# Mamba block with feed-forward: dt products of two channel blocks at a time, in the upper and lower rows of the array

## The edit

The two token halves of `dbl` now lie one above the other: tokens 0 to 255 in partitions 0 to 47, tokens 256 to 511 in partitions 64 to 111. `xproj` already left them so in PSUM; one copy of 128 x 256 takes them out, where two copies of 48 x 256 were made. `w_x` is padded with zeros to 64 columns and the dt weights are loaded twice, to rows 0 and 64. The dt products of blocks 0 and 1 are done together, and then those of 2 and 3: for each block and each token half a product of 64 rows and 256 columns, the lower half's in the lower rows of the array, each token half to a bank of its own. So the two banks of the ring hold two blocks, and `add_bias` reads half of each bank. `left` now waits, for either bank, until both blocks of the pair have been read. Both products of the first pair stand at (6, 3), where ("dt", 1) stood at (7, 2).

```diff
--- before.py
+++ after.py
@@ -52,7 +52,7 @@
     (1, 3): [("z", 0)], (2, 1): [("xi", 3), ("turn", 3)], (2, 3): [("sum", 0), ("z", 1), ("out", 0)],
     (3, 1): [("sum", 1)], (3, 3): [("z", 2)], (4, 1): [("z", 3)], (4, 2): [("out", 1)], (4, 3): [("sum", 2)],
     (5, 1): [("xproj", 0), ("sum", 3)], (5, 3): [("turn", 0)], (6, 1): [("sum", 4)],
-    (6, 2): [("x1T", 0), ("x1T", 1)], (6, 3): [("dt", 0)], (7, 1): [("sum", 5)], (7, 2): [("dt", 1)],
+    (6, 2): [("x1T", 0), ("x1T", 1)], (6, 3): [("dt", 0), ("dt", 1)], (7, 1): [("sum", 5)],
     (7, 3): [("gate", 0)], (8, 1): [("sum", 6), ("dt", 2), ("dt", 3)], (8, 2): [("gate", 1)],
     (8, 3): [("gate", 2), ("up", 0)], (9, 0): [("up", 1)], (9, 1): [("sum", 7)], (9, 3): [("up", 2)],
     (10, 1): [("gate", 3), ("turn", 1), ("sum", 8)], (10, 3): [("gate", 4)], (11, 1): [("up", 3)],
@@ -208,7 +208,7 @@
 
 
         w_in = sb("w_in", [P, DH, 2 * DI])
-        w_x = sb("w_x", [P, CB, R + 2 * N])
+        w_x = sb("w_x", [P, CB, P // 2])
         w_dt = sb("w_dt", [P, DI])
         w_out = sb("w_out", [P, CB, DM])
         w_g = sb("w_g", [P, DH, HD])
@@ -237,7 +237,7 @@
         b_all = sb("b_all", [P, N, T])
         c_col = sb("c_col", [P, 4, N])
         diag_c = sb("diag_c", [P, 4, N, TS])
-        dbl = sb("dbl", [P, T])
+        dbl = sb("dbl", [P, T // 2])
         drive = sb("drive", [P, 4, 2, T])
         h = sb("h", [P, HS, T + LAPS, 4])
         hT = sb("hT", [P, HTS, T])
@@ -253,7 +253,8 @@
 
         tp = [pb(f"tp{i}") for i in range(2)]
         yb = pb("yb")
-        ring = [pb(f"ring{i}") for i in range(RING)]
+        ring_all = ctx.enter_context(nc.psum_tensor("ring", [P, RING, 512], F32))
+        ring = [ring_all[:, i, :] for i in range(RING)]
         decay = [pb(f"decay{i}") for i in range(DECAYS)]
 
         def hidden_block(m):
@@ -289,8 +290,9 @@
             (cbias[:, :], conv_b),
         ]
         loads = [
-            (w_x[:, :, :], W_xT.rearrange("(a p) n -> p a n", p=P)),
+            (w_x[:, :, 0:R + 2 * N], W_xT.rearrange("(a p) n -> p a n", p=P)),
             (w_dt[0:R, :], W_dtT),
+            (w_dt[P // 2:P // 2 + R, :], W_dtT),
             (bdt[:, :], b_dt),
             (a_neg[:, :, :], A_log.rearrange("(a p) n -> p a n", p=P)),
             (dsk[:, :], D_skip),
@@ -319,9 +321,11 @@
 
 
 
-                wait(eng, a_dbl, k.count(2, 2))
-                eng.dma_start(bc_dram, dbl[R:R + 2 * N, :]).then_inc(st_bc, 16)
-                wait(eng, st_bc, k.count(16, 16))
+                wait(eng, a_dbl, k.count(1, 1))
+                for b in range(2):
+                    eng.dma_start(bc_dram[:, b * T // 2:(b + 1) * T // 2],
+                                  dbl[b * P // 2 + R:b * P // 2 + R + 2 * N, :]).then_inc(st_bc, 16)
+                wait(eng, st_bc, k.count(32, 32))
                 if b_first:
                     for g in range(4):
                         load_b(g)
@@ -479,7 +483,7 @@
                             diagonals(k, 2 * q + j - 2)
 
             nc.gpsimd.memset(w_dt[:, :], 0.0).then_inc(g_zero, 1)
-            nc.gpsimd.memset(dbl[:, :], 0.0).then_inc(g_zero, 1)
+            nc.gpsimd.memset(w_x[:, :, :], 0.0).then_inc(g_zero, 1)
             nc.gpsimd.memset(ident[:, :], 0.0).then_inc(g_set, 1)
             nc.gpsimd.memset(half_neg[:, :], -0.5).then_inc(g_set, 1)
             nc.gpsimd.memset(eps[:, :], EPS).then_inc(g_set, 1)
@@ -564,14 +568,14 @@
 
             def copy_dbl(k):
                 wait(eng, p_x, k.count(1, 1))
-                wait(eng, st_bc, k.count(16, 0))
-                for b in range(2):
-                    act(dbl[0:R + 2 * N, b * T // 2:(b + 1) * T // 2], bank("xproj", 0)[b * P // 2:b * P // 2 + R + 2 * N, 0:T // 2],
-                        ACT.Copy).then_inc(a_dbl, 1)
+                wait(eng, st_bc, k.count(32, 0))
+                act(dbl[:, :], bank("xproj", 0)[:, 0:T // 2], ACT.Copy).then_inc(a_dbl, 1)
 
             def add_bias(k, cb):
                 wait(eng, p_dt, k.count(4, cb + 1))
-                act(acc[:, cb, :], bank("dt", cb)[:, :], ACT.Identity, bias=bdt[:, cb:cb + 1]).then_inc(a_xb, 1)
+                half = (cb % 2) * T // 2
+                act(acc[:, cb, :].rearrange("p (b t) -> p b t", b=2), ring_all[:, :, half:half + T // 2], ACT.Identity,
+                    bias=bdt[:, cb:cb + 1]).then_inc(a_xb, 1)
 
             def softplus_log(k, half):
 
@@ -870,8 +874,8 @@
                 evacuated = {
                     "xi": (a_xi, (k + 1).count(8, 2 * n + 2)),
                     "z": (a_z, k.count(4, n + 1)),
-                    "xproj": (a_dbl, (k + 1).count(2, 2)),
-                    "dt": (a_xb, (k + 1).count(4, n + 1)),
+                    "xproj": (a_dbl, (k + 1).count(1, 1)),
+                    "dt": (a_xb, (k + 1).count(4, 2 * (n // 2) + 2)),
                     "turn": (v_y, (k if n < CB - 1 else k + -1).count(4, n + 1)),
                     "out": (v_r1, (k + -1).count(2, n + 1)),
                     "x1T": (a_x1T, (k + -1).count(2, n + 1)),
@@ -902,15 +906,24 @@
                 wait(eng, g_dc, k.count(4, 0))
                 for c in range(CB):
                     for b in range(2):
-                        last = mm(bank("xproj", 0)[b * P // 2:b * P // 2 + R + 2 * N, 0:T // 2], w_x[:, c, :],
+                        last = mm(bank("xproj", 0)[b * P // 2:(b + 1) * P // 2, 0:T // 2], w_x[:, c, :],
                                   u[:, k.parity, c, b * T // 2:(b + 1) * T // 2],
                                   start=c == 0, stop=c == CB - 1)
                 last.then_inc(p_x, 1)
 
             def dt_proj(k, cb):
+
+
                 if cb == 0:
-                    wait(eng, a_dbl, k.count(2, 2))
-                product(bank("dt", cb)[:, :], [(w_dt[:, cb * P:(cb + 1) * P], dbl[:, :])], p_dt)
+                    wait(eng, a_dbl, k.count(1, 1))
+                if cb % 2:
+                    for of in (cb - 1, cb):
+                        for b in range(2):
+                            rows = slice(b * P // 2, (b + 1) * P // 2)
+                            half = (of % 2) * T // 2
+                            last = mm(ring[b][:, half:half + T // 2], w_dt[rows, of * P:(of + 1) * P],
+                                      dbl[rows, :], start=True, stop=True)
+                    last.then_inc(p_dt, 2)
 
             def turn_y(k, cb):
```

## The program it belongs to

```python
# x: 8 sequences x 1024 tokens x 256; D_INNER 512, D_STATE 16, DT_RANK 16, HIDDEN 768, all float32
xi, z = split(einsum('bld,ed->ble', x, W_in))
u = silu(causal_conv4(xi) + conv_b)
dbl = einsum('blc,ec->ble', u, W_xproj)                       # 16 + 16 + 16 rows
dt = softplus(einsum('blr,cr->blc', dbl[..., :16], W_dt) + b_dt)   # what the change touches
Bs, Cs = dbl[..., 16:32], dbl[..., 32:]
h_t = h_{t-1} * exp(dt_t * A) + (dt_t * u_t) * B_t;  y_t = sum_s h_t * C_t
y = (y + u * D_skip) * silu(z)
x1 = layernorm(x + einsum('blc,dc->bld', y, W_out))
out = layernorm(x1 + (silu(x1 @ wg.T) * (x1 @ wu.T)) @ wd.T)  # 8-bit weights held as integers
```

## Baseline

| | before |
|---|---|
| median of 3 runs | 1987.26 us (1985.9 to 1991.51) |
| profiled execution: its own time, its span | 1987.71 us, 1986.0 us |
| PE (TensorE matmul) busy | 1788.7 us, 90% |
| DVE (VectorE) busy | 1699.5 us, 86% |
| ACT (ScalarE) busy | 1666.3 us, 84% |
| POOL (GpSimd) busy | 1496.6 us, 75% |
| mean granted TensorE clock | 0.978 of full speed |
| chain of waits, shares of the span | PE 41%, DVE 19%, ACT 15%, issue 14%, POOL 5%, DMA 5% |

### One profiled run, no edit

One profiled execution on the slowest core, in us unless ns is written; L12 is line 12 of the kernel. 1 busy time (PEld: TensorE's weight loads), 2 busy tenths in 40 slices (PEclk: granted clock), 3 DMA queues, 4 the chain that ended last, 5 costly groups with the idle time before them and its releaser, 6 DMA issues.

```text
span 1986.0 us, 43992 instructions
## 1 busy us (share of the span) xinstructions
PE 1788.7 (90%) x15616; PEld 1213.0 (61%) x15616; DVE 1699.5 (86%) x1924; ACT 1666.3 (84%) x2899; POOL 1496.6 (75%) x848
## 2 busy tenths in 40 slices
PE   4768999989899899999999999898999989898987
PEld 2455666666566566665666656575665666566664
DVE  4789898999889888898889988899988989989852
ACT  5799889898888979888798888989889898898941
POOL 2887978777697876978767796877878777798830
PEclk8899999999999999999999999999999999999998
DMA  6030131212012120121212012121121212021000
GB/s 190 3 107 3 4 115 3 97 24 97 24 4 101 21 98 24 15 105 3 98 24 91 28 3 98 25 96 24 26 95 3 97 24 97 22 48 62 1 22 11
DMA packets 171088, 101.07 MB, mean 51 GB/s; under 512 B 139344, under 2 KB 157008, under 8 KB 162656
## 3 DMA queue, kind: packets, MB, share of 16 engines
q1 hardware_dynamic: 170848, 97.98, 17.2%
HBM read 88.52 MB, written 9.44 MB: 49 GB/s over the span
## 4 chain that ended last, share of the span: by engine, by line
PE 41%; DVE 19%; ACT 15%; issue 14%; POOL 5%; DMA 5%; ACTq 0%; DVEq 0%; SPq 0%; POOLq 0%
PE ring L865 17%; PE tp L844 11%; DVE h L702 9%; PE ring L953 6%; DVE acc L723 5%; PE yb L858 5%; ACT hT L533 4%; POOL drive L407 4%; ACT decay L526 4%; ACT res L592 3%; DMA res<-in_x 3%; DMA out<-res 2%; DVE dt L731 1%; ACT xi L544 1%; DVE res L745 1%
## 5 line engine op out<-in xcount | busy, mean ns | idle before, releaser
L407 POOL TENSOR_TENSOR drive<-dtu,b_all 128x1024 f32<-128x1024 f32 x512 | 1216.3, 2402 | 59.0 <-DVE h L702 55.7
L526 ACT ACTIVATE decay<-dt,a_neg 128x512 f32<-128x512 f32 x1024 | 701.4, 706 | 92.8 <-DVE h L702 73.7
L844 PE MATMUL tp<-ident,h 128*128 128x128 f32 x4096 | 594.1, 282 | 141.3 <-ACT hT L533 101.5
L844 PEld LDWEIGHTS tp<-ident,h 128*128 128x128 f32 x4096 | 462.9, 143 | 392.9 <-ACT hT L533 210.0
L702 DVE TENSOR_TENSOR_SCAN h<-decay,h,drive 128x512 f32<-128x512 f32 x512 | 627.5, 1271 | 46.8 <-ACT decay L526 24.6
L533 ACT ACTIVATE hT<-tp 128x512 f32<-128x512 f32 x1024 | 584.4, 603 | 93.5 <-PE tp L844 91.8
L702 DVE TENSOR_TENSOR_SCAN h<-decay,drive 128x512 f32<-128x512 f32 x512 | 597.4, 1211 | 67.3 <-ACT decay L526 48.4
L858 PE MATMUL yb<-hT,diag_c 128*32 128x128 f32 x8192 | 280.4, 280 | 0.0
L865 PE MATMUL ring<-xt,w_in 128*128 128x512 f32 x512 | 248.7, 610 | 10.6 <-DMA w_in<-in_W_inT 6.5
L858 PEld LDWEIGHTS yb<-hT,diag_c 128*32 128x32 f32 x8192 | 214.2, 111 | 46.3 <-issue 40.1
L865 PE MATMUL ring<-xt,w_g 128*128 128x512 f32 x384 | 184.4, 604 | 2.3 <-DVE xi L757 1.4
(11 more groups left out here) (67 smaller groups left out, 1553.2 us busy)
## 6 DMA issues: line engine op xcount, KB each, us to landing
b_all<-bc_scratch SPq DMA_DIRECT2D x64, 1024.0 KB, 9.6
xt<-in_xT SPq DMA_DIRECT2D x16, 512.0 KB, 4.1
res<-in_x SPq DMA_DIRECT2D x16, 512.0 KB, 4.3
out<-res SPq DMA_DIRECT2D x16, 512.0 KB, 2.9
c_col<-bc_scratch SPq DMA_DIRECT2D x256, 2.0 KB, 2.4
w_in<-in_W_inT SPq DMA_DIRECT2D x2, 512.0 KB, 5.1
bc_scratch<-dbl SPq DMA_DIRECT2D x16, 64.0 KB, 1.6
w_g<-in_w_gT SPq DMA_DIRECT2D x1, 768.0 KB, 7.4
```

Source lines behind the costliest of these rows:

```text
L407: tt(drive[:, j % 4, :, :], src, b_all[:, n:n + 2, :], ALU.mult).then_inc(g_dr, 1)
L526: act(decay[decay_slot(k.parity, i)][:, :], dt[:, cb, :], ACT.Exp, scale=a_neg[:, cb, n:n + 1]).then_inc(a_da, 1)
L844: last = nc.tensor.transpose(tp[g % 2][:, b * P:(b + 1) * P], h[:, h_slot(k.parity, q), t0:t0 + TS, :].rearrange("p t s -> p (t s)"), iden ...
```

## Timing with the edit

Change in run time: +3.7%.

The changed kernel takes 2060.18 us (2058.33 to 2069.62), the one before 1987.56 us beside it: a ratio of 1.0368, 95% interval 1.0355 to 1.0381, or 72.6 us slower.

What follows compares the result with a forecast made beforehand. TensorE and ScalarE were taken to pace each other where the change acts. A slip of 4 to 6 us, about half recovered, left 2.4 us net in 16 chunks, 38 us slower: 2025 us, range 1972 to 2060.

Steps and rivals of the forecast that it cites:

- the dt products stood on the path: TensorE's chain of waits, some 30 us of each chunk: all four dt products lie on it, 4.1 us a chunk.
- what the removed work is worth in time: dt products on TensorE: 4.1 us a chunk becomes about 2.4, giving back 1.7 us a chunk, 28 us in all.
- the ScalarE copy that goes with it: ScalarE loses one small copy a chunk as well; no size was given.
- which waits come, and how long: Shared ring banks: first dt product starts 1.85 us later, after the second x1T eviction; gate products need biases 1 and 3.
- the second gate product slips: TensorE, each chunk: the added waits delay the second gate product by 4 to 6 us, shorter products already counted.
- about half comes back later in the chunk, in idle time of the engines: About half of the second gate product's 4 to 6 us slip is recovered, leaving 2.4 us net in each of 16 chunks.
- The way to the other side: Waits fall into slack of transposes and evictions; the 28 us come through almost whole, 1962 us; chance of faster 0.22.

## Looking back

### Why the prediction had the sign right and the size wrong

The main cause of the loss: a pair of dt products fills both PSUM banks of the ring with two blocks, so it can't start until both banks are free, and neither bank can be used again until both blocks have been read; one signal behind the second product releases both bias reads. With those rules and the new place, but the old products, the kernel took 2109.4 us, 122 us above before; with the new place alone 2011.7 us, 24 us above. So 98 us come from the coupling of the two banks. The paired products themselves, with the smaller copy beside them, give 49 us back (2109.4 against 2060.2 us), and 73 us remain.

1. Right: the dt products stood on the path, and they became as short as forecast, 40.1 us against 65.7, or 2.5 us a chunk against the 2.4 forecast. The chain of waits of the chunk that the forecast looked at has all four, with 0.96, 0.86 and, for the last two, 1.91 us; the row it cited shows the first alone. The Trainium skill, "TensorEngine Tiling (Array Packing)", section "Theoretical Speedup", gives up to 2x where the contracted dimension is at most 64. The trace agrees: 65.7 / 40.1 = 1.64.

2. Mis-sized: what the removed work is worth in time. 28 us were forecast, 1.7 us a chunk, and the ScalarE copy that goes with it was named without a price. With most of the stalls moved away, the old products and copies took 35 us more than the new ones. The forecast term itself was nearly right: by the second gate product the pairs brought 1.5 us a chunk. Another 1.0 us a chunk came behind the last up product, about half of it at the copy of `dbl`, where one copy of 0.38 us stands for two of 0.77 us together; where the rest comes from stays open (the wider xproj products and the store of `dbl` in two parts belong to the change too). With the stalls in place the old products took 49 us more. There they ran in part at the lower clock, and the saving in TensorE's busy time was 75.7 - 40.1 = 36 us.

3. Right: which waits come, and how long. The first pair waits for the second x1T eviction (a start 1.85 us later was forecast; the wait was 2.0 us in each of 14 chunks), the gate products wait for the second bias of each pair, and the second gate product slips by 5.4 us as a mean, where 4 to 6 us were forecast. In the chunks whose granted clock stayed at full speed until then it slips by 5.0 us; the rest comes with a fall of the clock, which the forecast did not have. Moves on ScalarE showed that these waits cause most of the loss: the biases put side by side gave 37.8 us back, the x1T evictions put side by side 28.2 us, both together 67.6 us.

4. Wrong, and the step that failed: "about half comes back later in the chunk, in idle time of the engines". Almost nothing came back. Of the mean slip of 5.4 us at the second gate product 5.0 us were still there when the next chunk reached the same work, and the smaller copy (0.38 us where two took 0.77) accounts for about as much as the difference. With the new place alone, and no copy changed, 1.76 us of delay at the second gate product were still 1.73 us there. The slip comes in 14 chunks, as the dt products of the first two have no x1 evictions to wait for: 14 times 5.0 us is 70 of the 72.6 us. The forecast counted 2.4 us in each of 16 chunks, 38 us; the two chunks too many hid a little of the error.
   The idle time it counted on was no reserve: TensorE's waits for the hT evictions were 101.5 us before and 104.5 us after, so they did not shrink to take up the delay. A reason that fits is that these are waits within one loop (scans, transposes, evictions, decays), so that a delay put into the loop moves them along with everything else; that is argued, not shown. The delay can be followed to GpSimd, whose wait for the scans rose by 76.6 us.

5. The way to the other side, that the waits fall into slack and the kernel takes 1962 us, was not seen. Even with the biases and the x1T evictions put side by side, which cut the waits for the biases from 50.4 to 19.3 us and those for the x1T eviction from 27.9 to 5.7 us, the kernel took 1992.6 us, 0.3% above before.

### What to carry to other kernels

Before two products are packed into one pass over the array, ask what they now share: a pair that needs two banks at once turns a rotation of two buffers into one buffer, and the last reader of both holds up the next user of either. With the old products that sharing cost 98 us here. The Trainium skill, "TensorEngine Tiling (Array Packing)", section "Restrictions and Gotchas", says that different row tiles write to different PSUM banks and cannot access the same one at the same time. No run here tried them in one bank. When the packing is worth it, move the readers on the other engines side by side in the same step (67.6 us here). Count a delay in a chunk in full unless a trace shows where it is taken up: here 5.0 of 5.4 us a chunk reached the next chunk, although every engine had idle time.

### What the runs showed of the hardware that was not expected

The granted TensorE clock fell after the new wait in the chunk shown. Stretches of that chunk in the changed kernel (us, busy time of each engine, granted clock, DMA share, GB/s):

```profile
core 0: us, PE busy (x) PEld busy (x) DVE busy (x) ACT busy (x) POOL busy (x), PEclk, DMA share, GB/s
946.00:948.40 2.40, 0.46 (x4) 0.22 (x2) 0.97 (x2) 2.31 (x5) 2.40 (x2) 1.00 0.42 3
948.40:950.00 1.60, 1.55 (x9) 0.93 (x9) 0.87 (x1) 0.00 (x0) 1.60 (x2) 0.68 0.45 8
950.00:951.20 1.20, 1.20 (x7) 1.20 (x7) 0.00 (x0) 0.05 (x1) 1.06 (x2) 0.50 0.44 3
951.20:953.00 1.80, 1.80 (x36) 1.35 (x34) 0.64 (x1) 1.80 (x4) 1.80 (x1) 0.67 0.41 3
953.00:956.00 3.00, 1.94 (x18) 1.34 (x11) 3.00 (x3) 3.00 (x6) 3.00 (x3) 1.00 0.24 2
```

TensorE was idle for 1.99 us, and then the clock stood at 0.50, which is 1.2 GHz; from 953 on it was at 2.4 GHz again. The first pair took 1.62 us, the second one, at full clock, 1.13 us; eight transposes took 1.97 us, and 1.04 us at the same place before. It does not happen in every chunk: near 206 us the pair waited 2.00 us as well, and took 1.13 us.

```profile
206.06 1.13 PE L924 MATMUL ring<-dbl,w_dt 64*128 64x256 f32 x8 [2.00 <-ACT xt L590]
```

The clock fell near the first pair in 7 of the 14 chunks that have this wait, and in none of them before the change. The wait for the x1T eviction does not decide it alone: with the biases put side by side that wait was 27.9 us as before the move, and the clock fell there in 3 of the 14 chunks.

The mean granted clock, as the median of all executions of a kernel, was 0.977 before, 0.966 after the change, 0.975 with the biases side by side, 0.971 with the x1T evictions side by side and 0.979 with both. So part of what either move gave back is the clock's. An estimate from the trace: in the changed kernel the second gate product starts 18.03 us after the transposes of x1 as a mean, and 17.54 us in the six chunks at full clock until then; 0.5 us in 14 chunks is 7 us of the 72.6. Falls later in the chunk are not in that figure.

The price of the shared banks has such a part too. With the old products and the pair's rules the first pair took 3.3 to 3.7 us in 8 of the 14 chunks, at the lower clock, and 2.0 us in the other six. Against the kernel with the new place alone the second gate product starts 5.7 us later as a mean, and 4.7 us later in those six.
